# A gated cross-attention layer on one core: another order on VectorE and GpSimd, the ffn scale in a split, a small product moved to ScalarE

## The chip, the core and the metric

The kernel runs on one core of a Trainium2 chip. The core has five engines that run their own instruction streams and meet through semaphores: TensorE (PE, matmuls and transposes), VectorE (DVE), ScalarE (ACT), GpSimd (POOL) and SyncE (SP), whose queue issues all DMAs here. The metric is the time of one execution on the device in microseconds, the median of several runs.

## The reference

`x` is 8 x 128 x 512, the context 8 x 128 x 512, all float32. One cross-attention layer with 32 heads of width 128 and one linear layer, both gated:

```
x = x + tanh(g_xattn) * xattn(layernorm(x), ctx)
x = x + tanh(g_ffn)   * (layernorm(x) @ (weight * weight_scale).T + bias)

xattn(h, c):  n = h * rsqrt(mean(h^2) + eps) * ln_weight
              q, k, v = n @ w_q.T, c @ w_k.T, c @ w_v.T      # 32 heads of 128
              p = softmax(q k^T + position_bias, masked)
              return h + (p v) @ w_out.T
```

## The kernel before

All matmuls are made of float32 numbers that are split in two parts: ScalarE copies a result out of PSUM as the high part, and a subtraction on VectorE (from PSUM) or GpSimd (from SBUF) gives the low part. A product of two split operands is three matmuls. Every transposed weight, every query, value, attention result and probability goes through such a split.

The work has four stages. First the keys of all 32 heads are computed, by a scheme that saves products, and stored in DRAM (to about 178 us of the span). Then come an entry, a loop of 14 iterations and an epilogue, each of which works on a pair of heads, and last a tail for the second layernorm and the ffn. An iteration on PE is, in this order: the queries Q of the first head in two halves, the attention A of the older pair's first head in four quarters, the scores S of the first head in four quarters, then Q, A and S for the second head, then the values V of the pair in four parts, then eight output products O. There are eight PSUM banks, and each of these steps takes the next one; a step waits until the step eight places before has been emptied. `evacuated` counts the emptied steps in the order in which VectorE does them, so an instruction of VectorE that is late holds back the count for all behind it.

Every engine's order is written out by hand. In an iteration VectorE transposes the raw weights (`transpose_weights`: TO, TQ, TV for output, query and value weights; the name of a unit has the head of the pair and the pair counted from the present one), computes low parts (`split_lo`), adds two attention parts (`sum_attention`), adds bias and finds maxima (`score_steps`), turns sums of exponentials into reciprocals (`invert_sums`), transposes the scaled probabilities in blocks (`block_probs`) and adds output products to `acc` (`accumulate`). GpSimd adds bias and mask (`add_bias_and_mask`), scales the probabilities (`normalize_probs`) and computes the low parts of weights, keys, probabilities and attention (`weight_lo`, `keys_lo_of`, `transposed_probs_lo`, `attention_lo`). ScalarE has the high parts, the exponentials, the normalised rows and the square roots. The blocked probabilities go to DRAM and come back transposed (`transpose_blocks` on SP) into `pT_f32`, of which ScalarE and GpSimd make `pT`.

Three waits matter for the steps below. `transpose_weights` waits until the unit two places before has left the double buffer `weight_f32`, that is for a `weight_lo` of GpSimd. `block_probs` waits for the scaling of its half and for a low part of `pT` of the head before:

```
dve.wait_ge(probs_ready, 2 * head + half + 1)
if not first:
    dve.wait_ge(blocks_stored[half], 16 * head)
    dve.wait_ge(pT_ready, 2 * head + half - 1)
```

In the epilogue the ffn weight is loaded, multiplied by its scale on GpSimd (line 727), transposed on PE in four steps TF and split like a query. In the tail the rows of a batch element go through statistics on VectorE (lines 1593 and 1594), the square root on ScalarE (line 990), reciprocal and `shift` on VectorE (lines 1598 and 1599), the normalised row on ScalarE (line 997), a transpose on PE, its split (lines 1003 and 1615), the ffn product on PE and the last addition on VectorE (line 1608).

Of the kernel before, what the change touches and what calls it, by code (L numbers as in the profile page):

```python
# [31 lines left out]
P = 128  # L32
# [39 lines left out]
def flamingo_layer(nc, x, ctx_rows, mask, g_xattn, g_ffn, pos_bias, ln_weight, w_q, w_k, w_v, w_out,  # L72
# [82 lines left out]
    with ExitStack() as stack:  # L155
# [96 lines left out]
        shift = sb("shift", [P, B], F32)  # L252

# [70 lines left out]
        wf_scaled = sem("wf_scaled")  # L324
        gated_bias_ready = sem("gated_bias_ready")
        norm_ready = sem("norm_ready")
        rows_added = sem("rows_added")
# [249 lines left out]
        def _(pool):  # L577
# [107 lines left out]
            weight_lo(entry_units, ("TQ", 0, 1))  # L685
            keys_lo_of(0, 1)
# [3 lines left out]
            normalize_probs(1)  # L690
# [33 lines left out]
            pool.wait_ge(scale_landed, 16)  # L724
            for h in range(2):
                pool.wait_ge(wf_landed[h], 16)
                nc.gpsimd.tensor_tensor(wf_raw[h], wf_raw[h],
                                        scale_col[:, 0:1].unsqueeze(2).to_broadcast([P, 2, D]),
                                        ALU.mult).then_inc(wf_scaled, 1)
# [40 lines left out]
        def _(act):  # L770
# [187 lines left out]
            split_hi(epi, ("Q", 1, 1))  # L958
            for j in range(C):
                split_hi(epi, ("TF", j))  # L960
# [27 lines left out]
            def tail_std(b):  # L988
                act.wait_ge(var_ready, 3 + b)
                nc.scalar.activation(std[:, b:b + 1], mean_var[:, b, 1:2], ACT.Sqrt,  # L990
                                     bias=eps_col[:, 0:1]).then_inc(std_ready, 1)

            def tail_rows(b):
                act.wait_ge(norm_ready, b + 1)
                if b >= 6:
                    act.wait_ge(bank_full, tail.done(("YT", b - 6)))
                nc.scalar.activation(y_tile[b % 6], acc[:, b, :], ACT.Identity,
                                     scale=rstd[:, b:b + 1], bias=shift[:, b:b + 1]).then_inc(y_ready, 1)
# [18 lines left out]
        def _(pe):  # L1017
# [182 lines left out]
            for j in range(C):  # L1200

                pe.wait_ge(wf_scaled, j // 2 + 1)
# [50 lines left out]
        def _(dve):  # L1253
# [244 lines left out]
            with dve.Fori(0, LOOPS) as i:  # L1498
                transpose_weights(body_units, ("TO", 0, 0), 128 * i + 128, i)
                transpose_weights(body_units, ("TO", 1, 0), 128 * i + 128, i)  # L1500
                split_lo(body, ("Q", 0, 0), i)
                split_lo(body, ("Q", 0, 1), i)
                transpose_weights(body_units, ("TQ", 1, 1), 64 * i + 128, i)
# [6 lines left out]
                split_lo(body, ("Q", 1, 0), i)  # L1510
                split_lo(body, ("Q", 1, 1), i)
                invert_sums(2 * i + 2, 0)
                invert_sums(2 * i + 2, 1)
                block_probs(2 * i + 2, 0)
                for j in range(B // 2):
                    sum_attention(body, ("A", 1, j), 2 * i + 1, i)
                block_probs(2 * i + 2, 1)
# [21 lines left out]
            split_lo(epi, ("Q", 0, 0))  # L1539
            split_lo(epi, ("Q", 0, 1))  # L1540
            transpose_weights(epi_units, ("TQ", 1, 1), 64 * PAIRS)
# [6 lines left out]
            split_lo(epi, ("Q", 1, 0))  # L1548
            split_lo(epi, ("Q", 1, 1))
            invert_sums(H - 2, 0)  # L1550
            invert_sums(H - 2, 1)
            block_probs(H - 2, 0)
            for j in range(C):
                split_lo(epi, ("TF", j))
            block_probs(H - 2, 1)
            for j in range(B // 2):
                sum_attention(epi, ("A", 1, j), H - 3)
            add_half, maximum = score_steps(epi, 1, 0, H - 1)
# [37 lines left out]
            def tail_norm(b):  # L1596
                dve.wait_ge(std_ready, 3 + b)
                chained(nc.vector.reciprocal(rstd[:, b:b + 1], std[:, b:b + 1]))
                nc.vector.scalar_tensor_tensor(out=shift[:, b:b + 1], in0=mean_var[:, b, 0:1], scalar=-1.0,
                                               in1=rstd[:, b:b + 1], op0=ALU.mult,  # L1600
                                               op1=ALU.mult).then_inc(norm_ready, 1)
# [64 lines left out]
```

## Time and profile before

| | us |
|---|---|
| median of three runs | 919.17 |
| the runs | 918.95, 919.17, 923.48 |
| the profiled execution | 923.04 |
| its span, first to last instruction | 921.3 |
| TensorE busy | 870.5 (94%) |
| VectorE, ScalarE, GpSimd busy | 622.7, 462.9, 661.1 |

A time line has one row for each run of like instructions: its start, the time to the end of the last, engine, line, operation, output and input, and how many; in brackets the idle time of the engine before it and who ended it. Matmuls overlap: the time that a row gives for one is longer than the distance to the next start. A list of waits gives the total, how often, and the longest. L601 is line 601 of the kernel.

### The profile page before, as it was taken

What the parts mean: (1) busy time and instruction counts of PE and PEld (TensorE: products, weight loads), DVE (VectorE), ACT (ScalarE), POOL (GpSimd) and SP (SyncE); (2) the same over time, 40 slices, a digit from 0 to 9 for tenths busy, and PEclk for the clock granted to TensorE, in tenths of its full rate; (3) what the DMA queues carried; (4) which work ended last, traced back from release to release, by engine and by line L of the source; (5) the groups of instructions that cost most, each with busy time, mean ns of one, the idle gap of its engine ahead of it and who ended that gap; (6) DMA issues with size and microseconds to landing.
All of it is one profiled execution on the core that took longest, in us unless ns stands there. A gap on an engine that the chain in (4) does not pass through costs nothing.

```text
span 921.3 us, 17898 instructions
## 1 busy us (share of the span) xinstructions
PE 870.5 (94%) x5008; PEld 764.8 (83%) x5008; DVE 622.7 (68%) x1316; ACT 462.9 (50%) x1275; POOL 661.1 (72%) x612
## 2 busy tenths in 40 slices
PE   5999999997999999999999999999999999998987
PEld 5888888885988898888888888888898888887866
DVE  6787777565576767675757657576767675757584
ACT  5334443364554555464647364555545464746732
POOL 5787887758776767677767777776777676776960
PEclk9999999997999999999999999999999999999999
DMA  8678666564573636464655556373646464652402
GB/s 228 158 179 197 164 168 164 156 149 92 121 136 94 123 100 122 102 126 99 125 105 132 95 116 117 95 138 98 128 95 127 95 127 102 125 122 61 144 12 81
DMA packets 436621, 113.26 MB, mean 123 GB/s; under 512 B 407152, under 2 KB 411248, under 8 KB 436592
## 3 DMA queue, kind: packets, MB, share of 16 engines
q1 hardware_dynamic: 436592, 112.90, 54.4%
q8 instruction: 14, 0.23, 0.1%
q14 instruction: 15, 0.12, 0.0%
HBM read 77.20 MB, written 35.65 MB: 123 GB/s over the span
## 4 chain that ended last, share of the span: by engine, by line
POOL 42%; issue 28%; PE 20%; DVE 5%; ACT 2%; POOLq 1%; SPq 1%; DMA 1%; DVEq 0%
PE bank L1130 17%; POOL attnT L612 8%; POOL scores_area L592 7%; POOL pT L618 7%; POOL kT L658 6%; POOL scores_area L601 5%; POOL woT L606 4%; PE bank L1029 3%; POOL wvT L606 2%; POOL wqT L606 2%; POOL acc L747 1%; DMA ctx_area<-in_ctx 1%; POOL kT L612 1%; DVE stats L1593 0%; PE bank L1020 0%
## 5 line engine op out<-in xcount | busy, mean ns | idle before, releaser
L1029 PE MATMUL bank<-wvT,ctxT 128*128 128x256 f32 x1536 | 188.3, 284 | 15.6 <-DVE attn_sum L1313 15.6
L1029 PEld LDWEIGHTS bank<-wvT,ctxT 128*128 128x128 f32 x1536 | 185.1, 192 | 18.7 <-DVE attn_sum L1313 18.7
L1029 PE MATMUL bank<-xT,wqT 128*128 128x512 f32 x768 | 183.5, 395 | 5.7 <-POOL wqT L606 5.5
L1029 PEld LDWEIGHTS bank<-xT,wqT 128*128 128x128 f32 x768 | 144.1, 190 | 39.0 <-DVE attn_sum L1313 8.1
L1029 PE MATMUL bank<-woT,attnT 128*128 128x512 f32 x720 | 166.4, 390 | 0.0
L1029 PEld LDWEIGHTS bank<-woT,attnT 128*128 128x128 f32 x720 | 134.1, 188 | 27.1
L830 ACT ACTIVATE scores_area<-scores_area,neg_max 128x128 f32<-128x128 f32 x256 | 99.8, 391 | 45.5 <-DVE neg_max L1296 41.4
L1323 DVE STREAM_TRANSPOSE rows<-scores_area 128x512 f32<-128x512 f32 x64 | 45.0, 704 | 111.1 <-POOL scores_area L601 109.1
L658 POOL TENSOR_TENSOR kT<-kept_area,kT 128x512 fp32r<-128x512 f32 x64 | 81.8, 1300 | 26.8 <-ACT kT L863 26.8
L612 POOL TENSOR_TENSOR attnT<-attn_sum,attnT 128x256 fp32r<-128x256 f32 x120 | 85.3, 747 | 14.4 <-ACT attnT L798 14.4
L1130 PE MATMUL bank<-tT,kw 128*128 128x512 f32 x384 | 91.9, 391 | 0.0
L592 POOL TENSOR_TENSOR scores_area<-mask_add,pos 128x1024 f32<-128x1024 bf16 x32 | 69.4, 2169 | 25.3 <-DVE scores_area L1287 22.6
L1265 DVE TENSOR_TENSOR qT<-bank,qT 128x512 fp32r<-128x512 f32 x64 | 44.3, 692 | 59.5 <-ACT qT L778 59.5
L1130 PEld LDWEIGHTS bank<-tT,kw 128*128 128x128 f32 x384 | 71.5, 188 | 14.6
L618 POOL TENSOR_TENSOR pT<-pT_f,pT 128x512 fp32r<-128x512 f32 x64 | 81.6, 1296 | 0.5 <-ACT pT L823 0.5
L601 POOL TENSOR_TENSOR scores_area<-scores_area,recips 128x512 f32<-128x512 f32 x64 | 65.4, 1041 | 21.3 <-DVE recips L1332 21.3
L606 POOL TENSOR_TENSOR wvT<-weight_f,wvT 128x512 fp32r<-128x512 f32 x34 | 43.5, 1297 | 47.2 <-ACT wvT L786 47.2
L1337 DVE TENSOR_TENSOR acc<-bank,acc 128x512 f32<-128x512 f32 x120 | 73.0, 672 | 2.0 <-PE bank L1029 2.0
L786 ACT ACTIVATE wvT<-weight_f 128x512 fp32r<-128x512 f32 x34 | 20.9, 632 | 106.4 <-DVE weight_f L1272 106.4
L1057 PE MATMUL bank<-kT,qT 128*128 128x256 f32 x256 | 65.0, 290 | 7.1 <-DVE qT L1265 5.6
L1130 PE MATMUL bank<-ctxT,kw 128*128 128x512 f32 x288 | 69.8, 396 | 1.7 <-DVE ctxT L1345 1.7
L1313 DVE TENSOR_TENSOR attn_sum<-bank,attn_part 128x256 f32<-128x256 f32 x128 | 49.4, 416 | 32.4 <-ACT attn_part L793 32.4
(113 smaller groups left out, 1662.5 us busy)
## 6 DMA issues: line engine op xcount, KB each, us to landing
keys<-staged SPq DMA_DIRECT2D x64, 256.0 KB, 2.9
kept_area<-keys SPq DMA_DIRECT2D x32, 512.0 KB, 4.0
blocked_probs<-rows SPq DMA_DIRECT2D x64, 256.0 KB, 2.0
pT_f<-blocked_probs SPq DMA_DIRECT2D x256, 64.0 KB, 2.6
raw<-in_L_xattn_w_k SPq DMA_DIRECT2D x64, 128.0 KB, 3.1
raw<-in_L_xattn_w_q SPq DMA_DIRECT2D x64, 128.0 KB, 3.1
raw<-in_L_xattn_w_v SPq DMA_DIRECT2D x64, 128.0 KB, 3.0
raw<-in_L_xattn_w_out SPq DMA_DIRECT2D x128, 64.0 KB, 2.4
```

The source lines that it names most:

```text
L592: nc.gpsimd.tensor_tensor(biases, mask_add[:, :, :], pos[:, s, :].unsqueeze(1).to_broadcast([P, B, P]), ALU.add).then_inc(bias_ready, 1)
L601: nc.gpsimd.tensor_tensor(part, part, factor, ALU.mult).then_inc(probs_ready, 1)
L606: nc.gpsimd.tensor_tensor(lo, flat, hi.bitcast(F32), ALU.subtract).then_inc(w_ready, 1)
L612: nc.gpsimd.tensor_tensor(lo, attn_sum[:, j, :, :], hi.bitcast(F32), ALU.subtract).then_inc(attn_ready, 1)
L618: nc.gpsimd.tensor_tensor(lo, whole, hi.bitcast(F32), ALU.subtract).then_inc(pT_ready, 1)
L658: nc.gpsimd.tensor_tensor(lo, landed, hi.bitcast(F32), ALU.subtract).then_inc(k_ready, 1)
L830: last = nc.scalar.activation(probs[:, b, :], probs[:, b, :], ACT.Exp, bias=neg_max[:, b:b + 1], accum_out=sums[:, b, 0:1])
L1029: last = nc.tensor.matmul(bank, stationary[s], moving[t], start=(m == 0), stop=(m == n - 1))
L1057: nc.tensor.matmul(bank, stationary[0], moving, start=True, stop=False)
L1130: last = nc.tensor.matmul(product_bank(product, u), kw[s][:, w, c, :], quarter(rows_T[t], c), start=(m == 0), stop=(m == 5))
L1313: nc.vector.tensor_tensor(attn_sum[:, j, :, :], blocks(part, step)[0], attn_part[:, j % 2, :, :], ALU.add).then_inc(evacuated, 1)
L1337: nc.vector.tensor_tensor(acc[:, b, :], banks[part.bank(step)][:, :], acc[:, b, :], ALU.add).then_inc(evacuated, 1)
```

## The change

The order changes in several places, and two small computations move. On VectorE, in the loop and in the epilogue, the transpose of the weight TQ(1,1) comes ahead of the low part of Q(0,1); the first `invert_sums` of the first head comes ahead of the low part of Q(1,1); the four `sum_attention` of the second head come ahead of both `block_probs` (in the loop they stood between the two, in the epilogue behind the second). On GpSimd, in the entry, `normalize_probs(1)` moves ahead of the low parts of the keys and of the transposed probabilities. In the epilogue GpSimd no longer scales the ffn weight: PE transposes it as loaded, ScalarE's copy of the transpose takes the scale as a per-partition operand, and VectorE's low part becomes a multiply and subtract in one instruction; these low parts move ahead of the second `invert_sums`. In the tail VectorE keeps the reciprocal alone. ScalarE negates the mean behind each square root and multiplies it with the reciprocal just before the row that uses it, with a wait on its own result between.

```diff
@@ gpsimd, entry
             weight_lo(entry_units, ("TQ", 0, 1))
+            normalize_probs(1)
             keys_lo_of(0, 1)
             transposed_probs_lo(0, 0)
             transposed_probs_lo(0, 1)
             add_bias_and_mask(0, 32, entry.done(("S", 1, 3)))
-            normalize_probs(1)
@@ gpsimd, epilogue
-            pool.wait_ge(scale_landed, 16)
-            for h in range(2):
-                pool.wait_ge(wf_landed[h], 16)
-                nc.gpsimd.tensor_tensor(wf_raw[h], wf_raw[h],
-                                        scale_col[:, 0:1].unsqueeze(2).to_broadcast([P, 2, D]),
-                                        ALU.mult).then_inc(wf_scaled, 1)
@@ scalar, epilogue
+            act.wait_ge(scale_landed, 16)
             for j in range(C):
-                split_hi(epi, ("TF", j))
+                hi, _, bank = target(epi, ("TF", j))
+                act.wait_ge(bank_full, epi.done(("TF", j)))
+                nc.scalar.activation(hi, bank, ACT.Copy, scale=scale_col[:, 0:1]).then_inc(hi_ready, 1)
@@ scalar, tail_std(b)
+                nc.scalar.activation(neg_mean[:, b:b + 1], mean_var[:, b, 0:1], ACT.Copy,
+                                     scale=-1.0).then_inc(mean_negated, 1)
@@ scalar, tail_rows(b)
                 act.wait_ge(norm_ready, b + 1)
+                act.wait_ge(mean_negated, b + 1)
+                nc.scalar.activation(shift[:, b:b + 1], neg_mean[:, b:b + 1], ACT.Copy,
+                                     scale=rstd[:, b:b + 1]).then_inc(shift_ready, 1)
+                act.wait_ge(shift_ready, b + 1)
@@ tensor, epilogue, for each TF
-                pe.wait_ge(wf_scaled, j // 2 + 1)
+                pe.wait_ge(wf_landed[j // 2], 16)
@@ vector, loop (the epilogue likewise for TQ 1, 1)
                 split_lo(body, ("Q", 0, 0), i)
+                transpose_weights(body_units, ("TQ", 1, 1), 64 * i + 128, i)
                 split_lo(body, ("Q", 0, 1), i)
-                transpose_weights(body_units, ("TQ", 1, 1), 64 * i + 128, i)
...
                 split_lo(body, ("Q", 1, 0), i)
+                invert_sums(2 * i + 2, 0)
                 split_lo(body, ("Q", 1, 1), i)
-                invert_sums(2 * i + 2, 0)
                 invert_sums(2 * i + 2, 1)
-                block_probs(2 * i + 2, 0)
                 for j in range(B // 2):
                     sum_attention(body, ("A", 1, j), 2 * i + 1, i)
+                block_probs(2 * i + 2, 0)
                 block_probs(2 * i + 2, 1)
@@ vector, epilogue
             split_lo(epi, ("Q", 1, 0))
+            invert_sums(H - 2, 0)
             split_lo(epi, ("Q", 1, 1))
-            invert_sums(H - 2, 0)
+            for j in range(C):
+                hi, lo, bank = target(epi, ("TF", j))
+                dve.wait_ge(hi_ready, epi.split(("TF", j)))
+                nc.vector.scalar_tensor_tensor(out=lo, in0=bank, scalar=scale_col[:, 0:1], in1=hi.bitcast(F32),
+                                               op0=ALU.mult, op1=ALU.subtract).then_inc(evacuated, 1)
             invert_sums(H - 2, 1)
+            for j in range(B // 2):
+                sum_attention(epi, ("A", 1, j), H - 3)
             block_probs(H - 2, 0)
-            for j in range(C):
-                split_lo(epi, ("TF", j))
             block_probs(H - 2, 1)
-            for j in range(B // 2):
-                sum_attention(epi, ("A", 1, j), H - 3)
@@ vector, tail_norm(b)
-                chained(nc.vector.reciprocal(rstd[:, b:b + 1], std[:, b:b + 1]))
-                nc.vector.scalar_tensor_tensor(out=shift[:, b:b + 1], in0=mean_var[:, b, 0:1], scalar=-1.0,
-                                               in1=rstd[:, b:b + 1], op0=ALU.mult,
-                                               op1=ALU.mult).then_inc(norm_ready, 1)
+                nc.vector.reciprocal(rstd[:, b:b + 1], std[:, b:b + 1]).then_inc(norm_ready, 1)
```

## Rows read from the trace of the kernel before

**Rows 1.** The page: busy us, share of the span and instructions of each engine

```profile
PE 870.5 (94%) x5008; PEld 764.8 (83%) x5008; DVE 622.7 (68%) x1316; ACT 462.9 (50%) x1275; POOL 661.1 (72%) x612
```

**Rows 2.** List of waits, PE, whole span: us in total, times, longest

```profile
PE bank L1029 <- DVE attn_sum L1313: 15.6, 15, 1.2
...
PE bank L1029 <- POOL wqT L606: 5.5, 15, 1.2
```

**Rows 3.** Time line of PE, one loop iteration: start us, us, then the work

```profile
474.24 5.60 PE L1029 MATMUL bank<-xT,wqT 128*128 128x512 f32 x24
...
483.98 5.73 PE L1029 MATMUL bank<-xT,wqT 128*128 128x512 f32 x24 [0.31 <-POOL wqT L606]
...
493.13 0.28 PE L1057 MATMUL bank<-kT,qT 128*128 128x256 f32 x1
493.25 0.28 PE L1058 MATMUL bank<-kT,qT 128*128 128x256 f32 x1
494.71 11.78 PE L1029 MATMUL bank<-wvT,ctxT 128*128 128x256 f32 x96 [1.18 <-DVE attn_sum L1313]
...
506.33 11.07 PE L1029 MATMUL bank<-woT,attnT 128*128 128x512 f32 x48
517.24 3.11 PE L1029 MATMUL bank<-xT,wqT 128*128 128x512 f32 x13
```

**Rows 4.** Time line of VectorE, the same iteration

```profile
480.50 0.69 DVE L1265 TENSOR_TENSOR qT<-bank,qT 128x512 fp32r<-128x512 f32 x1 [1.31 <-ACT qT L778]
481.11 0.70 DVE L1272 STREAM_TRANSPOSE weight_f<-raw 128x512 f32<-128x512 f32 x1
...
491.33 0.69 DVE L1265 TENSOR_TENSOR qT<-bank,qT 128x512 fp32r<-128x512 f32 x1 [1.57 <-ACT qT L778]
491.93 0.15 DVE L1329 TENSOR_REDUCE safe_sums<-sums 128x4 f32<-128x8 f32 x1
...
493.64 0.71 DVE L1323 STREAM_TRANSPOSE rows<-scores_area 128x512 f32<-128x512 f32 x1 [1.08 <-POOL scores_area L601]
494.27 0.71 DVE L1313 TENSOR_TENSOR attn_sum<-bank,attn_part 128x256 f32<-128x256 f32 x2
...
511.81 0.65 DVE L1265 TENSOR_TENSOR v<-bank,v 128x512 fp32r<-128x512 f32 x1
```

**Rows 5.** Time line of GpSimd, the same iteration

```profile
478.06 2.55 POOL L606 TENSOR_TENSOR woT<-weight_f,woT 128x512 fp32r<-128x512 f32 x2 [0.99 <-ACT woT L786]
482.56 1.29 POOL L606 TENSOR_TENSOR wqT<-weight_f,wqT 128x512 fp32r<-128x512 f32 x1 [1.95 <-ACT wqT L786]
```

**Rows 6.** Time lines of GpSimd, VectorE and PE, entry and first iteration

```profile
206.39 2.55 POOL L618 TENSOR_TENSOR pT<-pT_f,pT 128x512 fp32r<-128x512 f32 x2
...
211.00 2.05 POOL L601 TENSOR_TENSOR scores_area<-scores_area,recips 128x512 f32<-128x512 f32 x2
...
212.09 0.71 DVE L1323 STREAM_TRANSPOSE rows<-scores_area 128x512 f32<-128x512 f32 x1 [7.80 <-POOL scores_area L601]
...
225.00 7.65 PE L1029 MATMUL bank<-xT,wqT 128*128 128x512 f32 x24 [1.19 <-POOL wqT L606]
```

**Rows 7.** Windows, first iteration: busy us (and count) by engine, clock, DMA

```profile
222.00:228.00 6.00, 4.82 (x16) 3.95 (x16) 4.51 (x12) 4.06 (x12) 5.76 (x6) 0.50 0.85 133
```

**Rows 8.** Time line of PE, epilogue: first projection and values

```profile
818.61 5.74 PE L1029 MATMUL bank<-xT,wqT 128*128 128x512 f32 x24 [0.21 <-POOL wvT L606]
...
844.57 11.78 PE L1029 MATMUL bank<-wvT,ctxT 128*128 128x256 f32 x96 [0.18 <-DVE attn_sum L1313]
```

**Rows 9.** Groups by line, tail: busy us, mean ns, idle before and its releaser

```profile
L1599 DVE SCALAR_TENSOR_TENSOR shift<-mean_var,rstd 128x1 f32<-128x1 f32 x8 | 7.0, 879 | 0.3
...
L990 ACT ACTIVATE std<-mean_var,eps_col 128x1 f32<-128x1 f32 x8 | 2.4, 294 | 10.2 <-DVE mean_var L1594 10.2
```

**Rows 10.** One line's instructions, L1599: duration ns, and who waits for them

```profile
L1599 DVE SCALAR_TENSOR_TENSOR shift<-mean_var,rstd x8: 159/706/2940, 877.8 to 906.7; 128x1 f32<-128x1 f32 x8
...
  ACT scores_area L997: 5.7, 4
```

More of the change, by code:

```diff
@@ L252, in flamingo_layer @@
         shift = sb("shift", [P, B], F32)
+        neg_mean = sb("neg_mean", [P, B], F32)
         bank_full = sem("bank_full")
@@ L323, in flamingo_layer @@
         x1_started = sem("x1_started")
-        wf_scaled = sem("wf_scaled")
         gated_bias_ready = sem("gated_bias_ready")
         norm_ready = sem("norm_ready")
+        mean_negated = sem("mean_negated")
+        shift_ready = sem("shift_ready")
         rows_added = sem("rows_added")
@@ L1539, in _ @@
             split_lo(epi, ("Q", 0, 0))
+            transpose_weights(epi_units, ("TQ", 1, 1), 64 * PAIRS)
             split_lo(epi, ("Q", 0, 1))
-            transpose_weights(epi_units, ("TQ", 1, 1), 64 * PAIRS)
             for j in range(B // 2):
@@ L1548, in _ @@
             split_lo(epi, ("Q", 1, 0))
+            invert_sums(H - 2, 0)
             split_lo(epi, ("Q", 1, 1))
-            invert_sums(H - 2, 0)
+            for j in range(C):
[3 more added lines that the diff above has]
+                                               op0=ALU.mult, op1=ALU.subtract).then_inc(evacuated, 1)
             invert_sums(H - 2, 1)
-            block_probs(H - 2, 0)
-            for j in range(C):
-                split_lo(epi, ("TF", j))
-            block_probs(H - 2, 1)
             for j in range(B // 2):
                 sum_attention(epi, ("A", 1, j), H - 3)
+            block_probs(H - 2, 0)
+            block_probs(H - 2, 1)
             add_half, maximum = score_steps(epi, 1, 0, H - 1)
```

## The prediction

> **What bounds the kernel now.** I read the page first: TensorE (PE) is busy for 94% of the span, no other engine for more than 72% [rows 1]. So the kernel is as long as PE's work plus PE's gaps, and an edit on VectorE (DVE), GpSimd (POOL) or ScalarE (ACT) is worth the gaps that it closes. Next the list of waits, kept to PE: two lines come 15 times, a wait for an `attn_sum` of VectorE, 15.6 us together, and one for `wqT` of GpSimd, 5.5 us [rows 2]. Fifteen is the 14 loop iterations and the epilogue. The time line of one iteration shows where they lie [rows 3]. It runs from 474.24 to 517.24: 43.00 us. The last two score matmuls of the second head start at 493.13 and 493.25, 0.12 us apart, though each is shown 0.28 long. So the values could start at 493.37 and start at 494.71: 1.34 us lost, to `attn_sum`; that is the idle time of 1.18 in their row and the overlap of 0.16. The second projection's row, 483.98, has 0.31 of idle time; with the same overlap 0.47 us is lost, to `wqT`, and it could start at 483.51. The values' 96 matmuls then take 11.62 us (494.71 to 506.33) where 96 x 0.12 makes 11.52: 0.1 us for a restart without preloaded weights, which I count after both gaps. That is 2.0 us per iteration, and 41.0 us is the floor of an iteration with PE's work as it is.
>
> **The wait for wqT.** The weight TQ(1,1) goes from VectorE through ScalarE and GpSimd to PE. VectorE transposes it at 481.11, after the low part of Q(0,1), which starts at 480.50 as soon as ScalarE's copy of the same bank ends [rows 4]. The diff puts the transpose ahead of that low part. There it waits for one thing, the buffer that GpSimd frees with the low part of TO(0,0): that starts at 478.06 and is half of a pair of 2.55 us [rows 5], so it ends at about 479.35. The transpose (0.70) runs from 479.4 to 480.1. ScalarE takes it behind its copy of Q(0,1), at about 480.5. In the old trace 0.75 us lie between the transpose's end at 481.81 and GpSimd's start at 482.56; now GpSimd starts at about 481.2, and 1.29 us later [rows 5], at 482.5, the weight is there, against the 483.51 at which PE wants it. The 0.47 us goes, with 1 us to spare. The price: the low part of Q(0,1) is queued behind the transpose, and the transpose behind GpSimd. The low part is held to 480.5 anyway by ScalarE, and the transpose ends at 480.1, so it costs nothing; the cover is 0.4 us. If it is gone, the second half of the first head's scores waits.
>
> **The wait for attn_sum.** The values' first bank is freed by the sum at 494.27. Ahead of it on VectorE stand the low part of Q(1,1) at 491.33, two pairs of reduction and reciprocal from 491.93 to 492.56, and the blocking of the probabilities at 493.64, which waits 1.08 us for GpSimd's scaling [rows 4]. In the new order one reciprocal pair is done before the low part of Q(1,1), in time in which VectorE now waits 1.57 us for ScalarE; the sums come before both blockings. So after the low part (0.60 to the next instruction) come one pair, half of 0.63, and the sum. Even if the low part moved by no more than PE itself, 0.57 us to 490.76, the sum would start at 491.7 and end by 492.2, and PE, 0.57 us earlier too, wants it at 492.8. The 1.34 us goes with at least 0.6 us to spare. The blocking of the first half falls behind four sums that keep step with ScalarE, the second half's comes sooner; the stores of both and the loads of `pT_f` behind them stay in the same order in SP's queue, and GpSimd takes up what they bring only during the output stage. Both reciprocals come earlier for GpSimd.
>
> **What is late next in the loop.** The last products of the output stage wait for the low parts of the values V2 and V3; V2's is at 511.81, ending at 512.5 [rows 4]. An output matmul takes 11.07/48 = 0.23 us, a product of six 1.36 us [rows 3]; the seventh, which needs V2, starts at 514.5. That is 2.0 us of cover, and PE will come 2.0 us sooner. So the gain holds only if V2 moves too. It stands behind a blocking that waits for a scaling on GpSimd, and that ends a chain: sums, scores, exponentials of the second head, keys. That chain begins with the sums and blockings, which end 2 us sooner or more, so V2 moves as much. I take a period of 41.0 us and allow up to 41.4. Thirteen periods lie between the first start and the last: 13 x 2.0 = 26.0 us (21 to 27).
>
> **Entry.** VectorE stands 7.80 us until 212.09 for the scaling of head 1, which GpSimd does at 211.00, after the low parts of the keys and of `pT` [rows 6]. The diff puts the scaling ahead of these. The wait does not go altogether: by the code the same blocking also waits for the first low part of `pT`, which ends at 206.39 plus half of 2.55, and comes one scaling pair (2.05) later: 209.7, less some tenths of GpSimd's idle time. That is 2.6 us sooner, and the weights, the low part of Q(0,0) and the next `wqT` follow from there; the projection at 225.00 [rows 6] moves by as much, though here the transpose of TQ(1,1) does hold back Q(0,1), since GpSimd has keys to do first. This projection takes 7.65 us for its 24 matmuls, where 24 x 0.227 would be 5.4, and the granted clock is 0.50 from 222 to 228, the lower of the two levels, 1.2 GHz [rows 7]. PE will still stand there for some us, so I leave the clock as it is: 2.6 us, from 0 (the clock rises later within the projection) to 4.8 (it does not fall).
>
> **Epilogue.** GpSimd no longer scales the ffn weight, and PE's transposes of it need only the load. The scale goes into ScalarE's copies and VectorE's low parts, four of each: none to a few tenths, beside PE's work. From the first projection (818.61) to the values (844.57) are 25.96 us [rows 8]. In the loop the same way takes 494.71 - 474.24 = 20.47, without its gaps 18.6, and 16 transposes of half the columns add at most 16 x 0.12 = 1.9: 20.5. So the values come up to 5.5 us sooner. What follows is set by the probabilities of the last two heads, which go out to DRAM and back one after the other; that chain shortens only by what VectorE gains ahead of it. I take 3.4 us, nearer to that than to the 5.5; bounds 1 and 6.
>
> **Tail.** The shift is a 128x1 instruction of VectorE: eight take 7.0 us [rows 9], the shortest 0.159, the longest 2.94 [rows 10]. 7.0 - 8 x 0.16 = 5.7 us is standing still; ScalarE's normalised rows wait for it, four of them 5.7 us [rows 10], so it is on the way to the end. On ScalarE the negated mean is made while that engine waits for the next variance, and the shift costs no more than its other 128x1 instruction, 0.294 us [rows 9], with as many hand-overs: 0.15 us more a row, 1.2 in all. Net 4.5 us, from -1.2 (if the time on VectorE were hidden) to 5.7. The Trainium skill speaks against this edit: ScalarE: Activation LUTs, section Rules for kernel authors, gives additions and multiplications to VectorE and not to ScalarE. By that rule the edit would cost and give nothing back; the longest row speaks against the rule here.
>
> **Sum.** 26.0 + 2.6 + 3.4 + 4.5 = 36.5 us. The profiled execution took 923.04 us (span 921.3); the median of the runs is 919.17. One profile does not show where those 3.9 us lie, and I take the gain from the median: 882.7. From the profiled time it would be 886.5.
>
> **Rivals.** (1) The period stays near 42: V2 comes only half as much sooner, and PE waits in the output stage. For it: 2.0 us of cover against 2.0 of gain. Against: every link ahead of V2 moves. 13 us less gain: 895.7; chance 0.08. (2) The tail gains nothing, since its end hangs on PE's last products and VectorE's standing was beside them: 882.7 + 4.5 + 1.2 = 888.4. For it: some shifts are as short as 0.159, so the standing is not in every row. Against: the waits of ScalarE. Chance 0.07. The rule of the skill named above would end here too. (3) Slower: the transpose of TQ(1,1), now ahead of Q(0,1), waits for GpSimd, which has two value weights and two key halves to do before TO(0,0). The second half of the scores starts eight matmuls before 483.51, at 482.55; less 0.69 for the low part and 0.70 for the transpose, TO(0,0) must end by 481.1 (now 479.35). Past that the scores are late, then the exponentials, then GpSimd, which makes the next TO(0,0) late. It is slower than before from 36.5/14 = 2.6 us per iteration on; with 3 it is 919.17 - 36.5 + 42 = 924.7. For it: in the first iteration it will happen. Against: GpSimd is busy 72%, and stood 0.99 us before TO(0,0) [rows 5]. Chance 0.03. (4) Nothing changes, since other releasers end at the same moments as the named ones: 917 to 921; chance 0.03.
>
> **Numbers.** Forecast 0.79. The range 876 to 894 takes in rival 2, the 886.5, and the bounds of entry, epilogue and period; rivals 1, 3 and 4 are left out. 0.5%, or 4.6 us, is about what a measurement can tell here. Faster 0.94, within 0.5% 0.03, slower 0.03.
>
> **What would show it.** Right: PE's waits on `attn_sum` and `wqT` gone from the list; iterations 41.0 us apart; V2's low part done before the seventh output product; no wait of VectorE near 7.8 us on entry; 128x1 instructions of ScalarE under 0.3 us in the tail. Wrong: a new wait of PE on V or Q(0,1), a period over 41.5, or a tail no shorter than before.

## The result and the profile after

The changed kernel takes 889.12 us (median of 4 runs, 887.32 to 890.5) where the kernel before took 919.26 beside it (918.95 to 923.48): a ratio of 0.9659, interval 0.963 to 0.9688. The forecast was 882.7 us in a range of 876 to 894. The time lies in the range, 6.4 us above the forecast. The profiled execution took 888.33 us (span 886.5); the one of before took 923.04 (span 921.3). Line numbers of the changed kernel are a little higher: L1034 is the old L1029, L1270 the old L1265, L1318 the old L1313, L1620 the old L1615.

The page of the changed kernel, busy time of each engine; it answers to [rows 1]:

```profile
PE 858.2 (97%) x5008; PEld 760.9 (86%) x5008; DVE 617.3 (70%) x1308; ACT 468.7 (53%) x1291; POOL 656.9 (74%) x610
```

PE's work is the same 5008 matmuls; the gaps went from 50.8 us (921.3 - 870.5) to 28.3 (886.5 - 858.2). PE's busy time fell too, by 12.3 us. Of an iteration's 2.03 us the profile before counted 1.18 and 0.31 as idle and the remaining 0.54 as busy, so 7.0 of the 12.3 us belong to the loop's gaps and restarts; the rest was not followed row by row. The list of PE's waits shows which gaps are gone; it answers to [rows 2] (us in total, times, longest):

```profile
PE bank L1025 <- DMA ctx_area<-in_ctx: 7.0, 2, 3.6
PE bank L1062 <- DVE qT L1270: 6.2, 4, 3.2
PE bank L1062 <- POOL pT L620: 4.9, 2, 3.2
PE bank L1034 <- DVE ctxT L1620: 3.1, 4, 1.2
```

Both lines with 15 entries are gone. A new one has come: `pT` of GpSimd, two waits, 4.9 us. The time line of PE in one iteration answers to [rows 3]:

```profile
459.60 5.60 PE L1034 MATMUL bank<-xT,wqT 128*128 128x512 f32 x24
...
478.18 11.68 PE L1034 MATMUL bank<-wvT,ctxT 128*128 128x256 f32 x96
489.70 11.07 PE L1034 MATMUL bank<-woT,attnT 128*128 128x512 f32 x48
500.60 0.62 PE L1034 MATMUL bank<-xT,wqT 128*128 128x512 f32 x2
```

From 459.60 to 500.60 are 41.00 us, and every one of the 13 periods is 41.00; before, twelve were 43.00 and the last 43.37, 43.03 on the mean. The values' row has lost its idle time and starts 18.58 us after the projection where it was 20.47. What freed it shows in VectorE's time line of the same iteration, the answer to [rows 4]:

```profile
463.96 0.71 DVE L1277 STREAM_TRANSPOSE weight_f<-raw 128x512 f32<-128x512 f32 x1
465.88 0.69 DVE L1270 TENSOR_TENSOR qT<-bank,qT 128x512 fp32r<-128x512 f32 x1 [1.21 <-ACT qT L774]
...
476.21 0.76 DVE L1318 TENSOR_TENSOR attn_sum<-bank,attn_part 128x256 f32<-128x256 f32 x2
...
494.37 0.65 DVE L1270 TENSOR_TENSOR v<-bank,v 128x512 fp32r<-128x512 f32 x1
```

The transpose is done 1.2 us before ScalarE lets the low part of Q(0,1) start. The first sum of the pair ends at about 476.6, and PE wants the bank at 478.18: some 1.5 us to spare. V2's low part ends at 495.0; the seventh output product starts at 489.70 + 6 x 1.36 = 497.9.

The epilogue is another story. Its rows, which answer to [rows 8], are PE's projection and values, and then the two waits for `pT`, in order of time:

```profile
787.60 1.75 PE L1034 MATMUL bank<-xT,wqT 128*128 128x512 f32 x7
...
807.93 11.68 PE L1034 MATMUL bank<-wvT,ctxT 128*128 128x256 f32 x96
...
833.31 0.36 PE L1062 MATMUL bank<-pT,v 128*128 128x256 f32 x1 [3.15 <-POOL pT L620]
836.28 0.55 PE L1062 MATMUL bank<-pT,v 128*128 128x256 f32 x1 [1.79 <-POOL pT L620]
838.13 4.62 PE L1034 MATMUL bank<-woT,attnT 128*128 128x512 f32 x12
842.59 3.80 PE L1034 MATMUL bank<-wvT,kT 128*128 128x512 f32 x16
```

The values come 20.33 us after the projection, not 25.96. But from the values to the last output products, L1034 with `kT`, are 34.66 us, where the kernel before needed 28.23 (844.57 to 872.80). From the first projection to the last output products the epilogue is 0.8 us longer than before (54.99 us, 54.19 before). The twelve matmuls at 838.13 take 4.62 us; in the trace of before they took 2.91:

```profile
869.36 2.91 PE L1029 MATMUL bank<-woT,attnT 128*128 128x512 f32 x12
```

The windows around them (columns as in [rows 7]) of the changed kernel show the granted clock at 0.50, the lower level, 1.2 GHz, after PE had stood:

```profile
832.00:836.00 4.00, 1.18 (x8) 1.01 (x8) 0.00 (x0) 1.84 (x4) 2.29 (x2) 0.87 0.68 163
836.00:840.00 4.00, 3.72 (x13) 3.36 (x14) 1.18 (x3) 3.71 (x11) 4.00 (x5) 0.50 0.19 66
```

SP's time line of that stretch (start, us, line, transfer, count) shows what `pT` waited for:

```profile
811.73 6.24 SPq L525 DMA_DIRECT2D pT_f<-blocked_probs  x8
818.01 0.63 SPq L565 DMA_DIRECT2D raw<-in_x  x1
818.69 0.51 SPq L567 DMA_DIRECT2D last_rows<-in_x  x1
819.83 3.86 SPq L521 DMA_DIRECT2D blocked_probs<-rows  x2
826.38 5.32 SPq L525 DMA_DIRECT2D pT_f<-blocked_probs  x8
```

and the chain of work that ended last (start, us, what) has the store's first half:

```profile
819.83 6.54 DMA blocked_probs<-rows
```

Two reloads of x, 1 MB and 512 KB, are issued at 818.01 and 818.69, right behind the last head but one's loads of `pT_f`, and 1.1 us later the first 256 KB store of the last head's probabilities. It lands after 6.54 us; the loads of `pT_f` can start only then. In the trace of before 5.1 us lay between the last reload and this store, and the loads started 2.95 us behind the store:

```profile
844.62 5.34 SPq L523 DMA_DIRECT2D pT_f<-blocked_probs  x8
850.00 0.63 SPq L563 DMA_DIRECT2D raw<-in_x  x1
850.67 0.51 SPq L565 DMA_DIRECT2D last_rows<-in_x  x1
855.76 2.59 SPq L519 DMA_DIRECT2D blocked_probs<-rows  x2
858.71 5.32 SPq L523 DMA_DIRECT2D pT_f<-blocked_probs  x8
```

Counted from the epilogue's first projection, the store comes 4.9 us sooner than before (32.23 us, 37.15 before), but the last reload only 1.0 (31.09, 32.06) and the loads behind the store only 1.3 (38.78, 40.10). The second reload lands 7.0 us after its issue here and 7.3 before, at 825.7 and 858.0; in both traces the store lands about 0.7 us behind it.

The tail, from those last output products to the end of the span, went from 48.5 us to 43.9.

### The profile page after: what moved, and what is told of

It reads as the page before. It is cut to its first block and busy times, and to the rows that moved or that the text cites. A ratio compares the mean times of both kernels' runs of the same rounds, so it can differ in the third digit from the quotient of the medians.

```text
span 886.5 us, 17912 instructions
## 1 busy us (share of the span) xinstructions
PE 858.2 (97%) x5008; PEld 760.9 (86%) x5008; DVE 617.3 (70%) x1308; ACT 468.7 (53%) x1291; POOL 656.9 (74%) x610
## 5 line engine op out<-in xcount | busy, mean ns | idle before, releaser
L1034 PE MATMUL bank<-wvT,ctxT 128*128 128x256 f32 x1536 | 186.9, 283 | 0.0
L1034 PEld LDWEIGHTS bank<-wvT,ctxT 128*128 128x128 f32 x1536 | 185.5, 192 | 0.0
L1034 PE MATMUL bank<-xT,wqT 128*128 128x512 f32 x768 | 180.9, 391 | 0.0
L1034 PEld LDWEIGHTS bank<-xT,wqT 128*128 128x128 f32 x768 | 143.9, 189 | 29.5 <-POOL wqT L608 0.2
L1034 PE MATMUL bank<-woT,attnT 128*128 128x512 f32 x720 | 168.1, 392 | 0.0
L1034 PEld LDWEIGHTS bank<-woT,attnT 128*128 128x128 f32 x720 | 135.5, 190 | 27.5
L1270 DVE TENSOR_TENSOR qT<-bank,qT 128x512 fp32r<-128x512 f32 x64 | 44.2, 691 | 53.7 <-ACT qT L774 53.7
L608 POOL TENSOR_TENSOR wvT<-weight_f,wvT 128x512 fp32r<-128x512 f32 x34 | 43.6, 1308 | 45.0 <-ACT wvT L782 45.0
L608 POOL TENSOR_TENSOR wqT<-weight_f,wqT 128x512 fp32r<-128x512 f32 x32 | 41.6, 1298 | 37.2 <-ACT wqT L782 37.2
```

The source lines that it names most:

```text
L608: nc.gpsimd.tensor_tensor(lo, flat, hi.bitcast(F32), ALU.subtract).then_inc(w_ready, 1)
L1034: last = nc.tensor.matmul(bank, stationary[s], moving[t], start=(m == 0), stop=(m == n - 1))
L1270: nc.vector.tensor_tensor(lo, bank, hi.bitcast(F32), ALU.subtract).then_inc(evacuated, 1)
```

## The experiments

Twelve runs were made: eleven kernels, and the kernel before once more. Ratios are to the kernel before in the same series, whose median was 921.26 to 922.0.

**The transpose of TQ(1,1) alone.** The kernel before with

```diff
-                split_lo(body, ("Q", 0, 1), i)
                 transpose_weights(body_units, ("TQ", 1, 1), 64 * i + 128, i)
+                split_lo(body, ("Q", 0, 1), i)
```

> The kernel before with one edit: in the loop, VectorE's transpose of TQ(1,1) stands ahead of the low part of Q(0,1). Theory (the sum's own terms): TensorE's wait for wqT goes, 0.47 us and 0.1 us of restart an iteration, 13 or 14 times, so 7.4 to 8.0 us less than before, about 911.5; the wait for attn_sum stays, since what releases it keeps step with TensorE. Rival: the wait for attn_sum grows by what the other one loses, and the time stays at 918 to 919.

Measured: 900.73 us against 921.26, ratio 0.9783 (0.9752 to 0.9814): 20.5 us, more than twice what the theory said. The loop's period is 41.54 us and not 42.4. PE's waits for `attn_sum`, 15 times as before, fell from 15.6 us to

```profile
PE bank L1029 <- DVE attn_sum L1313: 3.8, 15, 0.3
```

So most of the wait for `attn_sum` hung on the late transpose as well. The traces show the way. ScalarE's queue has the split of TQ(1,1) ahead of the partial attentions. Two rows of ScalarE in the trace of before, then the same two with the transpose moved:

```profile
481.85 0.63 ACT L786 ACTIVATE wqT<-weight_f 128x512 fp32r<-128x512 f32 x1 [1.38 <-DVE weight_f L1272]
482.39 0.65 ACT L793 ACTIVATE attn_part<-bank 128x256 f32<-128x256 f32 x2
...
471.78 0.62 ACT L786 ACTIVATE wqT<-weight_f 128x512 fp32r<-128x512 f32 x1
472.31 0.65 ACT L793 ACTIVATE attn_part<-bank 128x256 f32<-128x256 f32 x2
```

Before, ScalarE stood 1.38 us for the transpose, and the first `attn_part` started 8.15 us after the iteration's projection at 474.24; VectorE stood 0.97 us for it. Now it starts 6.66 us after the projection at 465.65, 1.49 us sooner. Everything down to the sums of the second head (scores, maxima, exponentials, the low part of Q(1,1)) moves by as much: that low part starts 15.60 us after the projection where it was 17.09.

**The sums and reciprocals alone.** The kernel before with `invert_sums(2 * i + 2, 0)` ahead of the low part of Q(1,1) and the four sums ahead of `block_probs(2 * i + 2, 0)`, in the loop only:

```diff
+                invert_sums(2 * i + 2, 0)
                 split_lo(body, ("Q", 1, 1), i)
-                invert_sums(2 * i + 2, 0)
                 invert_sums(2 * i + 2, 1)
-                block_probs(2 * i + 2, 0)
                 for j in range(B // 2):
                     sum_attention(body, ("A", 1, j), 2 * i + 1, i)
+                block_probs(2 * i + 2, 0)
```

> The kernel before with one edit: in the loop, the first reciprocals stand ahead of the low part of Q(1,1) and the four sums of the second head ahead of the blocking. Theory: the 1.34 us and the 0.1 us of restart go in each iteration, 13 or 14 times, so 18.7 to 20.2 us less than before, 899 to 900.5, and the wait for wqT stays in the list. Rival (V2's low part is late): half of it, about 909.

Measured: 904.23 us against 921.26, ratio 0.9817 (0.9791 to 0.9843), 17.0 us; a period of 41.6 us, 1.41 less than 43.03; and the wait for `wqT` is still there, 5.5 us in 15. The gain is 1.7 us under the theory's lower end, which lies within the interval (14.5 to 19.3 us); the period fell by nearly the 1.44 us that it said. The two edits give 1.49 and 1.41 us an iteration alone and 2.03 together: they overlap in 0.87 us, and the floor of 41.0 us is reached only with both.

**How much slack the sums have.** The changed kernel with one, then four useless reductions of 128x512 on VectorE right ahead of the second head's sums:

```diff
                 invert_sums(2 * i + 2, 1)
+                for n in range(1):
+                    nc.vector.tensor_reduce(idle_work[:, n, :], acc[:, 7, :]..., ALU.max)
                 for j in range(B // 2):
                     sum_attention(body, ("A", 1, j), 2 * i + 1, i)
```

> The changed kernel with one useless reduction of 128x512 on VectorE in each loop iteration, about 0.7 us by the other reductions of that size, right ahead of the four sums of the second head. Theory: in the trace of the changed kernel the first sums end about 1.5 us before TensorE wants the bank, so nothing is lost: a period of 41.0 us and 889 us, as the changed kernel. Rival (the slack is the 0.6 us of the prediction's lower bound, or none): 0.1 to 0.8 us an iteration, 891 to 900.

> The same with four such reductions, about 2.6 us of work on VectorE. Theory: 1.5 us of it are covered and the rest stands on TensorE's way, 1.1 us and 0.1 us of restart in each of 14 iterations: a period of 42.1 to 42.2, a wait for attn_sum back in TensorE's list, and 905 us (901 to 907). Rival (the sums no longer stand on the way at all, or the delay is caught up before the values): 41.0 and 889.

Measured: 888.89 us with one (ratio 0.9643, 0.9617 to 0.9669) and a period of 41.00; 906.55 us with four (0.9845, 0.9819 to 0.9872) and periods of 42.18 to 42.22 in twelve cases and 43.19 in the last, 42.28 on the mean. The wait is back in PE's list of the second:

```profile
PE bank L1035 <- DVE attn_sum L1319: 12.8, 14, 1.0
```

The four reductions take 2.44 us and move the period by 1.2, of which 0.1 is the restart by the prediction's estimate: some 1.3 us were covered. The slack of the new order is that large, against the 0.6 that the prediction gave as its least.

**The entry alone.** The kernel before with GpSimd's `normalize_probs(1)` ahead of `keys_lo_of(0, 1)` and the low parts of `pT`:

```diff
             weight_lo(entry_units, ("TQ", 0, 1))
+            normalize_probs(1)
             keys_lo_of(0, 1)
...
-            normalize_probs(1)
```

> The kernel before with one edit: on entry GpSimd scales head 1 ahead of the low parts of keys and pT. Theory: 2.6 us less (0 to 4.8), about 916.6, by the sum of the prediction; the trace of the changed kernel, where the blocking starts 3.7 us sooner of which 0.9 us was there before the edit, says 2.8. Rival: TensorE's clock or another wait eats it, 919.

Measured: 917.13 us against 921.26, ratio 0.9955 (0.9932 to 0.9977), so 2.1 to 6.3 us. VectorE's time line has the blocking at

```profile
209.05 0.71 DVE L1323 STREAM_TRANSPOSE rows<-scores_area 128x512 f32<-128x512 f32 x1 [4.99 <-POOL pT L618]
```

so the wait ends with `pT`, as the prediction said, 3.0 us sooner (0.3 of it was there at the projection before). A window of this kernel, columns as in [rows 7]:

```profile
222.00:226.00 4.00, 3.97 (x18) 3.30 (x18) 3.93 (x12) 2.95 (x11) 4.00 (x5) 1.00 0.82 128
```

It starts with the projection at 222.03, which now has a granted clock of 1.00, the upper level, 2.4 GHz, and takes 5.71 us where 7.65 stood in [rows 6]. From the first projection of iteration 0 to that of the next are 49.05 us; in the trace of before they are 52.70. Of these 3.65 us 2.69 lie ahead of the projection at 222.03, which comes 15.77 us after the first where it came 18.46 after. The clock makes the projection 1.94 us shorter, but only 0.96 us is left at the end of the iteration: PE's wait for `attn_sum`, 0.23 us in this iteration before, is now

```profile
232.79 11.78 PE L1029 MATMUL bank<-wvT,ctxT 128*128 128x256 f32 x96 [1.21 <-DVE attn_sum L1313]
```

In the changed kernel itself the window from 220 to 224 still has 0.50 and the projection takes 6.67 us.

**The tail alone.** The kernel before with the shift made on ScalarE (the diff's parts for `tail_std`, `tail_rows` and `tail_norm`).

> The kernel before with one edit: in the tail the shift is made by ScalarE (negated mean, then times the reciprocal) and not by VectorE. Theory: 4.5 us less, about 914.7, since VectorE's 128x1 instructions stand 5.7 us beside GpSimd's work. Rival: the standing is beside TensorE's last products and nothing is gained, or 1.2 us lost: 919 to 920.

Measured: 918.21 us against 921.26, ratio 0.996 (0.9945 to 0.9976): 3.1 us (2.2 to 5.1). Its tail takes 43.98 us from the last output products to the end of the span. The old tail has two lengths: 48.5 us in three profiles (before, its second profile, and the sums alone), 45.9 to 46.2 in three others (the transpose alone, the entry alone, the epilogue alone). The two go with the first shift, which lasts 2.92 to 2.94 us in the three long ones and 0.67, 0.67 and 0.87 in the short ones. So the edit is worth 4.5 us against a long tail and 2 against a short one. The first shift of the trace of before, and GpSimd's rows beside it:

```profile
877.82 2.94 DVE L1599 SCALAR_TENSOR_TENSOR shift<-mean_var,rstd 128x1 f32<-128x1 f32 x1
...
877.19 2.55 POOL L747 TENSOR_TENSOR acc<-acc,last_rows 128x512 f32<-128x512 f32 x2
879.68 1.06 POOL L760 TENSOR_TENSOR pT_f<-pT_f,tanhs 128x512 f32<-128x512 f32 x1
```

Five of that trace's eight shifts run beside an instruction of GpSimd, take 0.63 to 2.94 us and end within 0.02 us of the end of one. The three that have none beside them take 0.16 us.

**Which form of the shift stands still.** The changed kernel, with the shift on VectorE again, but with two scalars and one tensor operand:

```diff
-                nc.vector.reciprocal(rstd[:, b:b + 1], std[:, b:b + 1]).then_inc(norm_ready, 1)
+                chained(nc.vector.reciprocal(rstd[:, b:b + 1], std[:, b:b + 1]))
+                nc.vector.tensor_scalar(shift[:, b:b + 1], mean_var[:, b, 0:1], -1.0, rstd[:, b:b + 1],
+                                        ALU.mult, ALU.mult).then_inc(norm_ready, 1)
```

ScalarE's two instructions for it go, with their waits.

> The changed kernel, with the shift back on VectorE, though as a multiplication by two scalars with one tensor operand and not as an instruction of two tensor operands. Theory A (only an instruction with two SBUF tensor operands stands still beside GpSimd): each takes under 0.3 us, and the time is the changed kernel's or up to 1.5 us less, as two hand-overs on ScalarE go: 888 to 889. Theory B (any 128x1 instruction of VectorE at this place stands beside GpSimd): 0.9 us on the mean as before, 893 to 894.

Measured: 886.72 us, ratio 0.9626 (0.9597 to 0.9655). The eight shifts (min/median/max in ns) are

```profile
L1601 DVE TENSOR_SCALAR shift<-mean_var,rstd x8: 213/214/215, 847.3 to 871.3; 128x1 f32<-128x1 f32 x8
```

None stands. Five of the eight run beside an instruction of GpSimd, the first, at 847.27, within two additions from 845.08 to 847.62; three run beside none, and all take the same. The edit changes the operation together with its operands. The operation itself is not the cause: the trace of before has another `scalar_tensor_tensor` in the tail, with one of its tensors in PSUM:

```profile
L1576 DVE SCALAR_TENSOR_TENSOR acc<-bank,tanhs,acc x8: 729/740/750, 874.4 to 896.8; 128x512 f32<-128x512 f32 x8
```

Five of these eight run beside GpSimd too, and none takes more than 0.75 us. So theory A holds: it is the form with two tensor operands in SBUF that waits for GpSimd, not VectorE's place in the tail. The Trainium skill has this as a rule: SBUF — State Buffer, section Who interferes with whom, says that a VectorE instruction with two SBUF inputs contends with a GpSimd one that reads SBUF and that one with at most one such input, outside the two-port modes, does not. The trace agrees, if the reciprocal, which `tensor_scalar` takes as one scalar per partition, is not counted as an input. The same page of the Trainium skill, section Summary: rules for kernel authors, has the second one to issue wait until the first finishes; here the 2.94 us from 877.82 to 880.76 began within one GpSimd instruction and lasted through the two behind it. The tail is 43.6 us against 43.9 with ScalarE's two instructions; the time is 1.3 us below what theory A gave, and its interval overlaps the changed kernel's, so no gain over that kernel is shown.

**The epilogue alone.** The kernel before with the ffn scale in the splits and VectorE's new order, in the epilogue only (the diff's parts for `wf_scaled`, `TF` and `epi`).

> The kernel before with the epilogue's edits alone: the ffn scale in the split of its transposes, and VectorE's new order there. Theory by the prediction: 3.4 us less, about 915.8 (1 to 6). Rival, by the trace of the changed kernel: the values come 5 us sooner, but the store of the last head's probabilities follows at once on the reload of x in SP's queue and takes 6.5 us where 2.0 is usual, so all of it is lost again: 918 to 920.

Measured: 921.23 us against 921.3, ratio 0.9997 (0.9984 to 1.001). Nothing is gained, as the rival had it, though its values come 20.47 us after the first projection. SP's time line has the store 1.2 us behind the reloads again, and the loads 6.0 us behind the store, which lands 0.7 us behind the second reload here too (857.7 and 857.0):

```profile
850.50 0.51 SPq L565 DMA_DIRECT2D last_rows<-in_x  x1
851.71 3.58 SPq L519 DMA_DIRECT2D blocked_probs<-rows  x2
857.73 5.32 SPq L523 DMA_DIRECT2D pT_f<-blocked_probs  x8
```

PE's time line has the same two waits:

```profile
864.66 0.39 PE L1054 MATMUL bank<-pT,v 128*128 128x256 f32 x1 [2.92 <-POOL pT L618]
867.77 0.55 PE L1054 MATMUL bank<-pT,v 128*128 128x256 f32 x1 [1.22 <-POOL pT L618]
```

**The reloads of x moved.** The changed kernel with SP's order changed: rows 0 to 3 as two loads, each as soon as the ffn transposes have left its buffer, and rows 6 and 7 behind the last head's loads (`pool.wait_ge` of the first four rows counts both):

```diff
+            sp.wait_ge(bank_full, epi.done(("TF", 1)))
+            sp.dma_start(raw[:, 2:4, :], x[2:4]...).then_inc(x_again_landed[0], 16)
+            sp.wait_ge(bank_full, epi.done(("TF", C - 1)))
+            sp.dma_start(raw[:, 0:2, :], x[0:2]...).then_inc(x_again_landed[0], 16)
             transpose_blocks(PAIRS - 1, 0)
-            sp.wait_ge(bank_full, epi.done(("TF", C - 1)))
-            sp.dma_start(raw[:, 0:4, :], x[0:4]...).then_inc(x_again_landed[0], 16)
-            sp.wait_ge(bank_full, epi.done(("S", 1, 3)))
-            sp.dma_start(last_rows[:, 0:2, :], x[6:8]...).then_inc(x_again_landed[2], 16)
             transpose_blocks(PAIRS - 1, 1)
+            sp.wait_ge(bank_full, epi.done(("S", 1, 3)))
+            sp.dma_start(last_rows[:, 0:2, :], x[6:8]...).then_inc(x_again_landed[2], 16)
```

> The changed kernel, with the reloads of x moved in SP's queue: rows 0 to 3 as two loads right behind the transposes of the ffn weight, ahead of the stores of the last head but one; rows 6 and 7 behind the loads of the last head. Theory (the reload takes the DMA engines from the small store): the first store of the last head lands in about 2.5 us and not 6.5, TensorE's two waits of 3.2 and 1.8 us for pT in the epilogue shrink to 1 or 2 in all, the clock stays up through the last output products, and the time is 3 to 5 us less than the changed kernel's 889.1: 884 to 886. Rival (the waits come from VectorE's and GpSimd's order): 889, or up to 1 us more.

Measured: 884.31 us against 921.3, ratio 0.9597 (0.9578 to 0.9616), which is below the changed kernel's interval. Its time line of SP:

```profile
819.94 3.01 SPq L521 DMA_DIRECT2D blocked_probs<-rows  x2
823.00 5.35 SPq L525 DMA_DIRECT2D pT_f<-blocked_probs  x8
```

and of PE:

```profile
831.27 0.36 PE L1064 MATMUL bank<-pT,v 128*128 128x256 f32 x1 [1.65 <-POOL pT L622]
833.62 2.91 PE L1036 MATMUL bank<-woT,attnT 128*128 128x512 f32 x12
```

The loads start 3.06 us behind the store and not 6.55; one wait of 1.65 us is left of 4.9; the twelve matmuls take 2.91 us again. From the values to the last output products are 29.24 us, 5.4 less than in the changed kernel. From the first projection to the last output products are 49.57 us, 4.6 less than before the change. This settles the epilogue: the same orders of VectorE and GpSimd, only the reloads out of the store's way, give the gain that the theory had (884 to 886). Two parts of the edit are not told apart: the first two reloads are issued some 14 us sooner, and the last falls behind the loads.

**Both, and GpSimd's order too.** The changed kernel with the reloads moved and the shift as `tensor_scalar`; then the same with this order of GpSimd, in the second kernel:

```diff
-            start_x1(0)
             transposed_probs_lo(H - 1, 0)
             transposed_probs_lo(H - 1, 1)
-            for b in range(1, 4):
+            for b in range(2):
                 start_x1(b)
             for j in range(B // 2):
                 attention_lo(("LA", 1, j), H - 1)
-            for b in range(4, B):
+            for b in range(2, B):
                 start_x1(b)
```

> The changed kernel with both of the edits that were faster: the reloads of x moved in SP's queue, and the shift on VectorE as a multiplication by two scalars. They lie in different stages and should add up: 0.3 to 2 us less than with the reloads alone, 882.5 to 884. Rival (the tail waits for TensorE either way): 884.3, as with the reloads alone.

> The same, with GpSimd's order in the epilogue changed: the low parts of the last head's pT ahead of the first addition of x, and the low parts of its attention behind the second addition and not behind the fourth. With the reloads moved, GpSimd starts pT at 829.86 where ScalarE's half is ready at about 828.7, and the last attention's low part at 836.17 waits behind three additions. Theory: 1 to 1.7 us less than without, 881 to 883. Rival (the additions are then late for the tail's first rows): no gain, or up to 1 us lost.

Measured: 884.27 us (ratio 0.9592, 0.9571 to 0.9613) and 884.16 us (0.959, 0.9566 to 0.9613), against 922.0. Neither can be told from the reloads alone, so the gains that the two theories gave, 0.3 to 2 us and 1 to 1.7, did not come. In the second, PE's wait for the first half of `pT` falls to 0.39 us, but the second half comes 2.47 us late, since ScalarE stood 3.05 us for its load, and the clock falls again (0.65 in the window from 836 to 840); from the first projection to the last output products are 51.54 us in its profile, where the first of the two has 49.52. The loads were issued at the same moments as with the reloads alone (823.03 and 823.00); why the last of them landed 1.3 us later there is open.

**The kernel before again.**

> The kernel before once more, for a second profile. The profiled execution took 923.04 us where the median is 919.2. If the 3.9 us are spread over the loop, its period will be 0.3 us lower here; if they lie in one place (the entry or the tail), the trace shows it there and the loop's 43.0 us stays. An execution of 919 us is wanted; one of 923 would leave it open.

Measured: 924.59 us, span 922.8, with the same period of 43.03 us and the long tail of 48.5 us. It gives no execution of 919 us, so it does not by itself place the 3.9 us. The loop is not where they lie, since the period is 43.03 us in all five profiles that have the old loop; the two lengths of the tail, 2.5 us apart, are the largest part that the profiles show. Another is the time from the start to the first projection of iteration 0, which is 205.5 to 207.5 us in the fourteen profiles.

## Why the prediction was right, and where its sum was off

Profile against profile the gain is 34.7 us (923.04 to 888.33); the sum said 36.5. By the starts of the projections it is made of 0.9 us ahead of iteration 0, 3.75 in iteration 0, 26.4 in the 13 periods, 0.8 lost in the epilogue and 4.6 gained in the tail. Most of the signs that the prediction named came: VectorE's wait on entry is 5.00 us, the shifts on ScalarE take 0.278 to 0.296 us, and the tail is shorter. The total alone would not have told which terms were right: 889.12 lies nearer to the 888.4 of rival 2, which is wrong, than to the forecast. The range held since the loop, 26 of the 34.7 us, came as forecast.

- **Loop, 26.0 us: right in size, wrong in its parts.** The period is 41.00 us, as forecast, and the 13 periods give 26.4 us. Rival 1 (V2 late) is out: V2's low part has 2.9 us to spare. But the prediction took the 0.47 us and the 1.34 us as two causes with a cure each. With the transpose moved alone, 0.92 us of the second wait went with the first. What the list of waits named was the last link. The step that let the low part of Q(1,1) move "by no more than PE itself, 0.57 us" was meant as a safe bound, but the part moved 1.49 us, as ScalarE's work behind the late weight did. The size did not suffer: both edits were made, and PE's gaps are what can be gained, whatever ended them.
- **Cover of the transpose.** It started at 463.96, and the low part of Q(0,1) was held by ScalarE until 465.88, so it costs nothing, as said. Rival 3 does not happen in the loop from the second iteration on. In iteration 0 its wait does come, as the prediction expected: the transpose stands 2.25 us for GpSimd until 218.55, and PE 2.03 us for the low part of Q(0,1) behind it.
- **Entry, 2.6 us: 3.65 by the trace.** The blocking's wait ends on `pT` as worked out. The 2.69 us ahead of the projection are the 2.6 of the sum. The clock was left as it was in the sum; alone the edit brings it up in time, a wait for `attn_sum` takes half of that back, and the bound of 4.8 held.
- **Epilogue, 3.4 us: nothing, in the changed kernel's profile 0.8 lost.** This is the term that failed, and its bounds of 1 to 6 did not hold it. The step before it was right: the values come 20.3 us after the projection, against 20.5. The step "what follows is set by the probabilities ... that chain shortens only by what VectorE gains" was wrong: VectorE's gain brought the store forward by 4.9 us, and the chain kept 1.3 of it. The reloads of x follow on the loads of the head before and came only 1.0 us sooner, so the 5.1 us that lay between them and the store shrank to 1.1, and the store landed about 0.7 us behind the second reload, as it had before. PE, whose values came 5.6 us sooner, stood for `pT` instead and then ran twelve matmuls at the lower clock. The prediction looked at SP's queue in the loop and not here. The Trainium skill bears on it: DMA: Bandwidth & Descriptors, section Two DMAs through the same engine are not ordered, says that within one queue of one DMA engine the descriptors start in order. The landings here agree with it. With 1.5 MB ahead of it the store took 6.54 us here, where the median of this kernel's 64 such stores is 2.0 us.
- **Tail, 4.5 us: 3.1 by the runs.** In the two profiles it is 4.6, but the profile of before had the long form. The mechanism is shown, and the rival that the tail gains nothing is out. The Trainium skill's rule that the prediction weighed (ScalarE: Activation LUTs, section Rules for kernel authors) would have had the edit cost time; the run of the tail alone went against it. With `tensor_scalar` VectorE does the same work with no loss against ScalarE (886.72 us, 889.12), so it was the form that cost, and not the engine.
- **From which time to subtract.** The prediction took the whole sum off the median, 882.7, and named 886.5 as the other end. The profile of before was a long execution (923.04), and part of what the sum removes, up to 2.5 us of the tail, is in it and not in the shorter ones. So the profiled time was the better start: 886.5 against 888.33 measured. In the 6.4 us between forecast and median this choice weighs 3.9 and the epilogue 4.2 (3.4 that did not come and 0.8 lost), and the median lies 0.8 above the profiled time; iteration 0 gave 1.1 back, the stretch ahead of it 0.9 and the loop 0.4.

## What to carry to other kernels

When two waits of the busiest engine follow each other in one period, trace both back to the queue that they share before adding their lengths: one late instruction can stand behind both. When an edit brings a small store forward that the chain hangs on, read the DMA queue for large transfers ahead of it that do not come forward as much: the store lands behind them, and the gain is lost. Subtract a sum that is made from one execution from that execution's time.

## What was not expected of the hardware

A 128x1 `scalar_tensor_tensor` of VectorE on two SBUF tensors took 0.63 to 2.94 us in the five cases beside GpSimd and 0.16 in the three without, and the same arithmetic as `tensor_scalar` with one tensor took 0.213 to 0.215 us in all eight cases, five of them beside GpSimd. The old tail takes 48.5 us or some 46 with no change in its code, and the two lengths go with one such instruction. Behind two waits of PE, of 3.15 and 1.79 us, the granted clock was 0.50, and twelve matmuls took 4.62 us and not 2.91; behind a single one of 1.65 us it was 1.00. So the loads that started 6.55 us behind the store and not 3.06 cost the epilogue 5.4 us.
